# Attention values and softmax denominators computed by one set of 32-column matmuls, with the division done on block-transposed rows

## The edit

The values of a head and a column of ones now share one 32-column stationary tile: columns 0 to 15 are the head's values, columns 16 to 31 are ones (in `v_rest`, ones only on the rows of real keys and the added zero column's row). The two heads of a pair go to two PSUM banks, `o_bank[0]` and `o_bank[1]`, and the matmuls with tiles of ones alone are gone, with their GpSimd constants. `divide` transposes each bank in 32x32 blocks, so that tokens lie on partitions and one column of each block is the denominator; it takes the reciprocal of that column alone, multiplies by it broadcast over the 16 values of each head, and transposes the blocks back into `att`. In the mix stages it acts on all 512 tokens of a half in three steps (`n` = 0, 1, 2) and no longer in four groups of 128; in the tail it goes by 128 tokens. The next half's first two batches wait for the transposes of their own bank and no longer for `att`.

```diff
-VALUES_AT = ([4, 8, 10, 17, 19, 20], [4, 8, 10, 16, 19, 19])
-DIVIDE_AT = ([11, 12, 13, 14], [10, 11, 12, 12])
-LAST_DIVIDE_AT = ([0, 0, 1, 1], [0, 0, 0, 0])
+VALUES_AT = ([4, 8, 10, 14, 18, 20], [4, 8, 10, 14, 18, 19])
+DIVIDE_AT = ([11, 12, 13], [10, 11, 12])
+LAST_DIVIDE_AT = ([0, 0, 1], [0, 0, 0])
...
-EARLY_DIVIDES = (2, 0)
...
-        a_bank, st_bank, o_bank, z_bank, small_bank = bank[0:2], bank[2:4], bank[4], bank[5], bank[6:8]
+        a_bank, st_bank, o_bank, small_bank = bank[0:2], bank[2:4], bank[4:6], bank[6:8]
...
-        v_rest = [sa(f"v_rest{b}", [P, H // 4, 2, RP]) for b in range(B)]
+        v_rest = [sa(f"v_rest{b}", [P, H // 4, 4, RP]) for b in range(B)]
...
 def values(c, half, batch):
...
-                if batch == 0:
-                    if hf:
-                        pe.wait_ge(att_made, TT * hf)
-                    if c % PER_B == 0 and half == 0:
-                        pe.wait_ge(small_act, act_count(("vr", b)))
-                for ps, main, rest in ((o_bank, v_main[b], v_rest[b]), (z_bank, None, None)):
+                if batch < 2 and hf:
+                    pe.wait_ge(pv_turned, 2 * TT * (hf - 1) + TT * (batch + 1))
+                if batch == 0 and c % PER_B == 0 and half == 0:
+                    pe.wait_ge(small_act, act_count(("vr", b)))
+                for a in (0, 1) if batch == 2 else (batch,):
                     for pair in range(G // KC):
-                        rows_ = ps[32 * pair:32 * pair + 32, :]
+                        rows_ = o_bank[a][32 * pair:32 * pair + 32, :]
+                        r = pair // 2
                         if batch < 2:
-                            h = half * HH + 2 * pair + batch
-                            w = z_main[:, batch, :] if main is None else main[:, h, :]
-                            ins = mm(rows_, w, pt[:, (UN * hf + 4 * batch + pair) % UN, :], start=(batch == 0), stop=False,
-                                     skip_group_check=True)
+                            ins = mm(rows_, v_main[b][:, half * HH + 2 * pair + a, :], pt[:, (UN * hf + 4 * a + pair) % UN, :],
+                                     start=True, stop=False, skip_group_check=True)
                         else:
-                            r = pair // 2
-                            w = z_rest[:, pair % 2, :] if rest is None else rest[:, half * 2 + r, pair % 2, :]
-                            ins = mm(rows_, w, pt[:, (UN * hf + 8 + r) % UN, :], start=False, stop=True, skip_group_check=True)
+                            ins = mm(rows_, v_rest[b][:, half * 2 + r, 2 * (pair % 2) + a, :], pt[:, (UN * hf + 8 + r) % UN, :],
+                                     start=False, stop=True, skip_group_check=True)
...
-            def divide(c, half, t):
+            def divide(c, half, n, t):
 
                 hf = 2 * c + half
-                toks = slice(t * P, (t + 1) * P)
-                if t == 0:
-                    dve.wait_ge(pv_done, 3 * hf + 3)
-                if half == 0 and c:
-                    dve.wait_ge(small_full, job_at[("fold", c - 1, t)] + 1)
-                if hf:
-                    dve.wait_ge(att_made, TT * (hf - 1) + t + 1)
-                steps.up(v.reciprocal(rz[:, toks], z_bank[:, toks]))
-                steps.settle()
-                v.tensor_tensor(att[:, half, toks], o_bank[:, toks], rz[:, toks], ALU.mult).then_inc(att_made, 1)
+                t0, t1 = (0, TT) if t is None else (t, t + 1)
+                toks, blks = slice(t0 * P, t1 * P), slice(t0 * P // RP, t1 * P // RP)
+                if n == 0:
+                    if t0 == 0:
+                        dve.wait_ge(pv_done, 3 * hf + 3)
+                    for a in range(2):
+                        v.transpose(ot[:, a, toks], o_bank[a][:, toks]).then_inc(pv_turned, t1 - t0)
+                    dve.wait_ge(pv_turned, 2 * TT * hf + (2 * TT if t is None else 2 * t1))
+                    steps.up(v.reciprocal(rz[:, :, blks], ot[:, :, :].rearrange("p a (k j) -> p a k j", j=RP)[:, :, blks, DH]))
+                    steps.settle()
+                if n == 1:
+                    steps.up(v.tensor_tensor(attt[:, blks, :].rearrange("p k (a d) -> p a k d", a=2),
+                                             ot[:, :, :].rearrange("p a (k j) -> p a k j", j=RP)[:, :, blks, 0:DH],
+                                             rz[:, :, blks].unsqueeze(3).to_broadcast([P, 2, (t1 - t0) * P // RP, DH]), ALU.mult))
+                    steps.settle()
+                if n == 2:
+                    if half == 0 and c:
+                        dve.wait_ge(small_full, job_at[("fold", c - 1, TT - 1)] + 1)
+                    v.transpose(att[:, half, toks], attt[:, blks, :].rearrange("p k j -> p (k j)")).then_inc(att_made, t1 - t0)
```

More of the change, by code:

```diff
@@ L69, in mix_steps @@
         if c:
-            steps += [("divide", c - 1, (1, t)) for t in range(0 if last else sum(EARLY_DIVIDES), TT) if LAST_DIVIDE_AT[last][t] == i]
+            steps += [("divide", c - 1, (1, n, None)) for n in range(3) if LAST_DIVIDE_AT[last][n] == i]
             steps += [("fold", c - 1, t) for t in range(TT) if FOLD_AT[last][t] == i]
@@ L75, in mix_steps @@
         steps += [("values", c, divmod(n, 3)) for n in range(6) if VALUES_AT[last][n] == i]
-        steps += [("divide", c, (0, t)) for t in range(TT) if DIVIDE_AT[last][t] == i]
+        steps += [("divide", c, (0, n, None)) for n in range(3) if DIVIDE_AT[last][n] == i]
         if last:
@@ L83, in mix_steps @@
             steps.append(("spread", 1, 0))
-        if c < 2 and i == 2 * UN:
-            steps += [("divide", c, (1, t)) for t in range(EARLY_DIVIDES[0])]
         if c < 2 and i == STATS_AT[c]:
@@ L97, in mix_steps @@
             steps.append(("mask", c + 2, 0))
-    if c < 2:
-        steps += [("divide", c, (1, t)) for t in range(EARLY_DIVIDES[0], sum(EARLY_DIVIDES))]
     return steps
@@ L132, in tail_steps @@
         if i < TT:
-            steps.append(("divide", c, (1, i)))
+            steps += [("divide", c, (1, n, i)) for n in range(3)]
         if 1 <= i < 1 + TT:
@@ L300, in build @@
         pairsel = sa("pairsel", [P, 2, P])
-        z_main = sa("z_main", [P, 2, RP])
-        z_rest = sa("z_rest", [P, 2, RP])
         zero = sa("zero", [P, 1])
@@ L332, in build @@
         nmT = sa("nmT", [H, CH], F32R)
-        rz = sa("rz", [P, CH])
+        ot = sa("ot", [P, 2, CH])
+        rz = sa("rz", [P, 2, CH // RP])
+        attt = sa("attt", [P, CH // RP, RP])
         att = sa("att", [P, KC, CH])
@@ L399, in build @@
         scan_full, scan_read = sem("scan_full"), sem("scan_read")
-        st_full, exp_done, pv_done, att_made = sem("st_full"), sem("exp_done"), sem("pv_done"), sem("att_made")
+        st_full, exp_done, pv_done, pv_turned, att_made = sem("st_full"), sem("exp_done"), sem("pv_done"), sem("pv_turned"), sem("att_made")
         stats_made, qhi_made, qlo_made, khi_made, kdhi_made, klo_made = (
             sem("stats_made"), sem("qhi_made"), sem("qlo_made"), sem("khi_made"), sem("kdhi_made"), sem("klo_made"))
-        values_zeroed, sel_made, max_made, x1_made, xn2_made = sem("values_zeroed"), sem("sel_made"), sem("max_made"), sem("x1_made"), sem("xn2_made")
+        values_filled, sel_made, max_made, x1_made, xn2_made = sem("values_filled"), sem("sel_made"), sem("max_made"), sem("x1_made"), sem("xn2_made")
         below_made, lex_made, gate_made, onehot_made, before_made, what_made, slots_full, tok_made, more_made = (
@@ L1103, in keys @@
                 if b == 0:
-                    act.wait_ge(values_zeroed, 1)
+                    act.wait_ge(values_filled, 1)
                 ps = full(("v", b))
[L1106 to L1109, removed]
+                a.activation(v_main[b][:, :, 0:DH], ps[:, 0:D].rearrange("p (h d) -> p h d", d=DH), ACT.Copy).then_inc(small_act, 1)
                 ps = full(("vr", b))
@@ L1112, in keys @@
                 for i in range(4):
-                    ins = a.activation(v_rest[b][32 * i:32 * i + 32, :, i // 2, DH * (i % 2):DH * (i % 2) + DH], src[:, :, i, :], ACT.Copy)
+                    ins = a.activation(v_rest[b][32 * i:32 * i + 32, :, i, 0:DH], src[:, :, i, :], ACT.Copy)
                 ins.then_inc(small_act, 1)
@@ L1510, in low2 @@
                 v.tensor_tensor(w2_lo[s][:, :, :], w2_sb[s][:, :, :], w2_hi[s][:, :, :].bitcast(F32), ALU.subtract).then_inc(w2lo_made, 1)
-            for t in v_main + v_rest:
-                ins = v.memset(t[:], 0.0)
-            ins.then_inc(values_zeroed, 1)
+            for b in range(B):
+                v.memset(v_main[b][:, :, :], 1.0)
+                steps.up(v.memset(v_rest[b][:, :, :, :], 0.0))
+            steps.settle()
+            for b in range(B):
+                for i in range(4):
+                    ins = v.memset(v_rest[b][32 * i:32 * i + MR + 1, :, i, DH:RP], 1.0)
+            ins.then_inc(values_filled, 1)
             for stage, c in STAGES:
```

## What the kernel has to compute

```python
# x: (2,1024,256), context: (2,154,256), 16 heads of 16 columns, mask (2,1024,154)
xn = layernorm(x)
q = (xn @ Wq).reshape(B, N, 16, 16).transpose(0, 2, 1, 3)
k, v = split((context @ Wkv))                       # 154 keys per batch entry
attn = einsum('bhnd,bhmd->bhnm', q, k) * 16 ** -0.5
attn = where(mask, -max, attn)
attn = softmax1(attn)          # softmax with one more column of zeros, which is dropped
out = einsum('bhnm,bhmd->bhnd', attn, v)
x = x + out @ Wproj + bproj
# then: layernorm, router over 8 experts (top 1, capacity 384), GELU FFN of each expert, added to x
```

## Where the time went without the edit

| what | value |
|---|---|
| time, median of 3 runs | 375.47 us (375.43 to 378.79) |
| profiled execution, its own span | 376.1 us |
| TensorE matmul (PE) busy | 309.0 us, 82% |
| TensorE weight load (PEld) busy | 208.8 us, 56% |
| VectorE (DVE) busy | 276.1 us, 73% |
| ScalarE (ACT) busy | 174.0 us, 46% |
| GpSimd (POOL) busy | 139.2 us, 37% |

### Profiler output for the unedited kernel

One profiled execution on the slowest core, in us unless ns is written; L12 is line 12 of the kernel. 1 busy time (PEld: TensorE's weight loads), 2 busy tenths in 40 slices (PEclk: granted clock), 3 DMA queues, 4 the chain that ended last, 5 costly groups with the idle time before them and its releaser, 6 DMA issues.

```text
span 376.1 us, 6200 instructions
## 1 busy us (share of the span) xinstructions
PE 309.0 (82%) x1947; PEld 208.8 (56%) x1947; DVE 276.1 (73%) x622; ACT 174.0 (46%) x309; POOL 139.2 (37%) x160
## 2 busy tenths in 40 slices
PE   3898799999999999989996704787889879999760
PEld 2454234346355453625442604686879878998750
DVE  5879485778895596949778564578787887879961
ACT  5363233434255323523554221574666758685640
POOL 7899016000230010000101148047656583848343
PEclk9999899999999999999999555999999999999996
DMA  8738691024702280030036037735443745431000
GB/s 220 235 87 219 201 272 63 1 64 142 166 3 95 88 201 14 1 119 0 2 112 224 2 127 186 266 113 162 140 157 124 223 154 149 157 102 35 2 16 11
DMA packets 33069, 43.75 MB, mean 116 GB/s; under 512 B 6267, under 2 KB 24183, under 8 KB 32913
## 3 DMA queue, kind: packets, MB, share of 16 engines
q1 hardware_dynamic: 30737, 38.26, 34.2%
q0 software_dynamic: 2304, 5.14, 5.2%
HBM read 32.24 MB, written 12.22 MB: 118 GB/s over the span
## 4 chain that ended last, share of the span: by engine, by line
PE 43%; DVE 16%; issue 16%; DMA 8%; ACT 6%; SPq 3%; POOL 2%; PEld 2%; PEldq 1%; DVEq 1%; ACTq 1%; POOLq 0%
PE bank L874 7%; PE bank L1024 4%; PE bank L848 4%; PE bank L879 4%; DVE rz L1360 4%; PE bank L903 3%; ACT h_hi L1233 3%; PE bank L851 3%; PE bank L811 3%; PE bank L812 3%; DMA qs<-q_dram 2%; ACT h L1232 2%; DMA xg<-rows,tok_load 2%; PE bank L1012 2%; PE bank L855 2%
## 5 line engine op out<-in xcount | busy, mean ns | idle before, releaser
L1134 ACT ACTIVATE pt<-bank 128x512 f32<-128x512 f32 x80 | 47.0, 598 | 70.3 <-PE bank L851 56.8
L1338 DVE TENSOR_REDUCE mx<-bank 128x4 f32<-128x512 f32 x64 | 42.1, 683 | 14.1 <-PE bank L812 12.9
L1232 ACT ACTIVATE h<-bank,b1T 128x256 f32<-128x256 f32 (+1 forms) x64 | 33.4, 521 | 36.6 <-PE bank L1012 22.2
L663 POOL TENSOR_SCALAR var<-xr 128x1 f32<-128x1 f32 (+1 forms) x7 | 1.8, 261 | 130.3 <-DVE xr L1373 130.3
L698 POOL TENSOR_TENSOR w_lo<-w_sb,w_hi 128x2048 fp32r<-128x2048 f32 x7 | 32.2, 4593 | 44.8 <-ACT w_hi L1239 44.8
L1012 PE MATMUL bank<-gT_hi,w_hi 128*128 128x256 f32 (+1 forms) x128 | 30.6, 322 | 19.0 <-ACT h_hi L1233 11.5
L1360 DVE RECIPROCAL rz<-bank 128x128 f32<-128x128 f32 x32 | 30.4, 949 | 18.2 <-PE bank L879 18.1
L1024 PE MATMUL bank<-w_hi,h_hi 128*128 128x256 f32 x136 | 40.1, 295 | 0.9 <-DVE h_lo L1584 0.5
L1577 DVE SCALAR_TENSOR_TENSOR xg<-y,xg 128x256 f32 (+1 forms) x24 | 37.1, 1546 | 3.2 <-DVE y L1573 2.1
L1024 PE MATMUL bank<-w_lo,h_hi 128*128 128x256 f32 x136 | 38.4, 282 | 0.0
L1024 PE MATMUL bank<-w_hi,h_lo 128*128 128x256 f32 x136 | 38.4, 282 | 0.0
(11 more groups left out here) (177 smaller groups left out, 686.9 us busy)
## 6 DMA issues: line engine op xcount, KB each, us to landing
w_sb<-in_L_ffn_w_dram SPq DMA_DIRECT2D x16, 1024.0 KB, 5.6
qs<-q_dram SPq DMA_DIRECT2D x12, 512.0 KB, 7.0
rows<-xr SPq DMA_DIRECT2D x4, 520.0 KB, 3.2
xr<-in_x_dram SPq DMA_DIRECT2D x4, 512.0 KB, 6.1
q_dram<-q_hi SPq DMA_DIRECT2D x4, 512.0 KB, 2.9
q_dram<-q_lo SPq DMA_DIRECT2D x4, 512.0 KB, 3.6
out_dram<-xr SPq DMA_DIRECT2D x4, 512.0 KB, 4.3
b_sb<-in_L_ffn_b_dram SPq DMA_DIRECT2D x1, 1024.0 KB, 6.8
```

The source lines that it names most:

```text
L1134: a.activation(pt[:, n % UN, :], st_bank[n % 2][:, :], ACT.Exp, scale=SCALE).then_inc(exp_done, 1)
L1232: a.activation(h32[:, f % 2, 0:width], h_bank[f % 4][:, 0:width], ACT.Gelu, bias=b_)
L1338: v.tensor_reduce(mx[:, t, 4 * u:4 * u + 4], scan_bank(c, n)[:, :].rearrange("p (h m) -> p h m", h=4), AX_X, ALU.max).then_inc(scan_read, 1)
```

## Forecast, written ahead of the run

The prediction took TensorE to set the pace in the mix stages, with VectorE not the limit on average. Its sum was 375.5 - 16.7 - 1 + 3 = about 361 us, range 356 to 367.5 us.

## On the chip

Change in run time: +3.0%.

| kernel | time, median | runs | profiled span | mean granted clock |
|---|---|---|---|---|
| before | 375.45 us (374.17 to 378.79) | 4 | 376.1 us | 0.946 |
| changed | 387.18 us (385.45 to 390.42) | 4 | 385.8 us | 0.930 |

The changed kernel is slower: ratio 1.030, 95% interval 1.0254 to 1.0347.

The account below looks back on a forecast made before the run.

Parts of the forecast that it names:

- The bound: Mix stages: TensorE, busy 52.57 of 54, 50.58 of 52 and 33.40 of 36 us, sets the pace; savings come off nearly one for one.
- The matmuls removed: Values in the mix stages: z_main matmuls go, minus 16.7 us on TensorE over eight halves; z_rest's 8.3 us not saved.
- VectorE's price: Division in the mix stages: 3.1 us a half on VectorE where it was 4.96, minus 15 us in all.
- The strongest way to a loss that was named: VectorE, mix stages: transposes cost about 2 us each, VectorE becomes the limit, about 380 us; slower by over 1%: chance 0.04.
- I take 3 us back for it: Mix stages: 3 us lost as scores wait for exponentials, scan banks wait for VectorE, and the division comes in undivided pieces.
- 1 us of waiting saved elsewhere: Mix stages: of TensorE's idle 5.4 us, some spent waiting for VectorE, 1 us would be saved.
- The tail: Division after the mix stages: more, shorter instructions per 128 tokens, taking about as long as before.

Follow-up runs that it names:

- the best kernel tried: Changed kernel with second-half division of chunks 0 and 1 queued early, values batches at old steps, and chunk 2's second-half division by 128 tokens: 366.26 us, ratio 0.974.

## Afterwards

### Why the prediction was wrong

The forecast was 361 us, faster by 14.5; the changed kernel took 387.2 against 375.5, slower by 11.7. The mix stages are the stages in which attention is computed, and a boundary is the place where one chunk of 512 tokens ends and the next begins.

**The main cause.** The change removes work from TensorE and VectorE, but also moves the rest of it, and the moves cost more than the work was worth. In the mix stages (up to 208 us) TensorE's waits grew by 16 us, and the half clock behind three of them took another 5, while the matmuls removed gave back some 10 (all from one profile of each kernel). Two moves make this. First, the division of each chunk's second half went from four pieces of 128 tokens, two of them done early in VectorE's idle time, to one piece of 512, queued on VectorE behind the next chunk's `q_lo` (the low part of its queries) and its first scan of the score maxima: the projection then waited 3.6, 3.6 and 2.1 us, each followed by some 3.4 us at 1.2 GHz for 2.4. With that division alone queued early again in chunks 0 and 1, still undivided, the kernel took 377.7 us. Second, the values batches of the second half went from steps 17 and 19 to 14 and 18 (16 and 19 to 14 and 18 in the last chunk), which left TensorE nothing to do while VectorE finished the maxima and ScalarE the last exponential (4.9 and 2.7 us of waits). With those steps alone put back, it took 375.9 us. With both, and every instruction of the new values and division kept, it took 368.3 us, 2.2% faster than the kernel before.

**The bound: right for the average, not for the boundaries.** The prediction said that TensorE sets the pace, as it was busy 96% of the mix stages, and that time taken off it comes off the end. That holds while the order keeps it fed. It was fed because the order fitted: in the kernel before, the first projection of the first boundary began without a wait, and two groups of tokens had been divided early. Making just those two groups late, in chunks 0 and 1 of the kernel before, cost 4.9 us (380.9 for 376.1), with no instruction added.

**The matmuls removed: somewhat too much.** The prediction took 16.7 us off TensorE, 2.1 us per half, 14.6 for the seven halves behind the first. Taken at full clock, TensorE's busy time in these seven fell by some 10 us in the changed kernel and by some 12 with the values at their old steps. There, three of the second halves were 1.5 to 2.1 us shorter than before (20.3 to 18.2, 17.1 to 15.2, 13.5 to 12.0); the fourth was 0.9 us shorter (17.8 to 16.9). Why the last 2 us don't come isn't shown.

**VectorE's price: right.** It was put at 3.1 us for a half's division, and measured 3.1 (two transposes 1.30 to 1.38, reciprocal 0.35, multiply 0.69, transpose back 0.70). The strongest way to a loss that was named, transposes at 2 us each, didn't happen: they take 0.69 us each. The loss came on another way, which was not priced.

**The step that failed: "I take 3 us back for it".** The prediction named that the woven order was set for the longer matmuls, and that the division comes in undivided pieces, and gave both together 3 us, with 1 us of waiting saved elsewhere. They measured 16 us of waits and 5 us of clock. With these 21 us in place of both terms the prediction's own sum gives 375.5 - 16.7 + 21 = about 380 us, a loss; the smaller yield of the matmuls removed (10 us for 14.6) takes it to some 384, and the last 3 us aren't broken down. The term was guessed, and could have been read: the diff deletes the early divisions, and the timeline of the kernel before shows them filling VectorE's gap before `q_lo`. The change puts 3.1 us of division and scans of 0.69 us ahead of the first projection, where the kernel before had the first two groups of 128 divided by then. Nor was any term set for the clock, which stood at 1.00 in all three stretches that the prediction went by.

**The tail: right.** The division of a group of 128 tokens took about as long as before, 1.35 us for 1.24; from the last values matmul to the end both kernels took 177 to 178 us.

What stays open: the best kernel tried is 366.3 us, not 361. TensorE still waits there 1.9 us for the maxima, and 1.3 us once ahead of a scores matmul for nothing that the profile shows, in the mix stages; this wasn't pursued.

### What to carry to other kernels

When several engines follow a woven order, price a change in two sums: the work removed, and for each step moved, what now stands between its input and the first instruction that needs its output, on every queue that it passes. A larger, cheaper piece of vector work is safe where its whole length fits into idle time of its engine; elsewhere its first consumer may wait for all of it, as it did here for 3.6 us. Put a schedule change and an arithmetic change into separate runs, since here the arithmetic was worth 2% and the schedule cost 5%.

### What the runs showed of the hardware

A wait on TensorE can cost more than its length. The two waits of 3.6 us for `att` were followed by about 3.4 us at the half clock in each of the two profiles in which they stood (in one place by 6.8 us), which added 1.7 us or more. With shorter waits it differed from run to run of nearly the same program. The wait of 2.0 to 2.1 us for `att` at the third boundary was followed by 3.4 us at half clock in the changed kernel, and by none in the kernel with the division of the first two boundaries queued early; the half chunk in which it stands took 20.2 and 18.6 us. The wait of 1.9 us for the maxima at 119 to 121 us in the changed kernel left the clock at 1.00, and the same wait in that other kernel was followed by 3.4 us at half clock, 0.58 over these 4 us:

```profile
121.00:125.00 4.00, 3.94 (x25) 2.17 (x26) 0.18 (x1) 2.27 (x5) 0.00 (x0) 1.00 0.72 245
```

```profile
119.00:123.00 4.00, 4.00 (x19) 1.95 (x19) 0.00 (x0) 1.52 (x3) 0.00 (x0) 0.58 0.82 268
```

What decides between the two isn't shown by these runs. The times of the kernel with the division early spread over 6.6 us, and the mean granted clock goes with them: 0.946 in the two fastest of its ten runs (374.8 and 374.9 us), 0.925 to 0.933 in the five slowest (378.5 to 381.5). Which of the two makes the other wasn't tested.

A 32x32-block transpose on VectorE of 128x512 four-byte elements took 0.69 us from PSUM and 0.70 us from SBUF, the time of a max scan over as many elements (0.68 us), and the reciprocal cost 949 ns for 128 elements a partition (from PSUM) but 353 ns for 32 (from SBUF). A half of 512 tokens had four of the first, 3.8 us, and has one of the second: taking the reciprocal of one column for 16 is where VectorE's saving comes from.
